# A decoder on eight cores: the order of VectorE's and ScalarE's work between the mixing layer's last norm and the unpacked layer

### Which function is being tuned?

```
x = layernorm(x + attention(x, Wqkv, Wout))
x = layernorm(x + mixing(x, ctx))              # softmax(q k^T) of ctx, applied to the columns of x
x = layernorm(x + ffn_fp4(x, ...))             # weights unpacked from 4 bits, silu gate, RMS norm
x = layernorm(x + linear_attention(x, ...))
x = layernorm(x + state_scan(ctx, z=x, ...))   # dt = softplus(...), 16 states, y *= silu(z)
x = layernorm(x + ffn(x, ...))
```

### Which lines change?

It moves instructions within two queues and adds or removes none.

On VectorE, `norm_write` of tile 2 and the first two stages of piece 14's unpacking go ahead of the wait for the exponential; they stood behind the minimum. And `norm_write` of tile 3 goes ahead of the first polynomial step; it stood behind it.

On ScalarE, the four copies of turned tokens to f_xT go ahead of the two logarithms and the four Relus; they stood behind them. They now follow the polynomial's start.

```
@@ scan_scalar
     nc.scalar.activation(k.s_poly[:], k.s_abs[:], ACT.Identity, scale=-1 / 4, bias=k.s_cut[:, 4:5]).then_inc(k.s_poly_ok, 1)
+    for f in range(NE):
+        plan.wait_full(act, ("xT2", f))
+        plan.released(nc.scalar.copy(k.f_xT[:, f, :], plan.psum(("xT2", f))), ("xT2", f))
     nc.scalar.activation(k.s_cut[:, 1:2], k.s_cut[:, 0:1], ACT.Ln, bias=1.0).then_inc(k.s_log_cut_ok, 1)
     act.wait_ge(k.s_over_ok, 1)
     nc.scalar.activation(k.s_log[:], k.s_log[:], ACT.Ln, bias=k.s_cut[:, 3:4]).then_inc(k.s_ln_ok, 1)
     for t in range(NE):
         plan.released(nc.scalar.activation(k.s_dt[:, t, :], plan.psum(("dt", t)), ACT.Relu,
                                            bias=k.s_small[:, t, TAPS + 1:TAPS + 2]), ("dt", t))
-    for f in range(NE):
-        plan.wait_full(act, ("xT2", f))
-        plan.released(nc.scalar.copy(k.f_xT[:, f, :], plan.psum(("xT2", f))), ("xT2", f))
     silu_gate(0)
@@ scan_vector
     mixed(2)
+    unpack(k, dve, UNPACK_SOFTPLUS, 0)
+    unpack(k, dve, UNPACK_SOFTPLUS, 1)
+    norm_write(k, dve, 1, 2, 2)
 
     dve.wait_ge(k.s_cut_ok, 1)
     dve.wait_ge(k.s_e_ok, 1)
     nc.vector.tensor_scalar(k.s_abs[:], k.s_exp[:], LN1P_CUT, None, ALU.min).then_inc(k.s_min_ok, 1)
-    norm_write(k, dve, 1, 2, 2)
-    unpack(k, dve, UNPACK_SOFTPLUS, 0)
-    unpack(k, dve, UNPACK_SOFTPLUS, 1)
     mixed(3)
+    norm_write(k, dve, 1, 3, 3)
     polynomial(0)
-    norm_write(k, dve, 1, 3, 3)
     polynomial(1)
     polynomial(2)
```

### What does the profiler show before the change?

How to read it: one execution, slowest core, us unless ns; L and a number is a source line. 1 busy time by engine, 2 the same in 40 slices (tenths; PEclk the granted TensorE clock), 3 DMA queues, 4 the chain that set the end, 5 groups by cost and what they waited for, 6 DMA issues and landing times.

```text
span 496.8 us, 7145 instructions; the slowest of 8 cores (493.2 to 496.8 us)
## 1 busy us (share of the span) xinstructions
PE 438.0 (88%) x2088; PEld 293.8 (59%) x2088; DVE 374.2 (75%) x556; ACT 253.6 (51%) x431; POOL 201.9 (41%) x154
## 2 busy tenths in 40 slices
PE   3789997999778999679999999996899677999995
PEld 2458886666656654334444444442678454999994
DVE  0648557998698789698999989997799666644643
ACT  1545346787346463939767977540235441335330
POOL 0026443887346212253554655657266271000001
PEclk9989998999898999879999999999699896999998
DMA  8900009544227504200000700000037030336301
GB/s 200 317 2 1 1 5 180 134 112 98 53 65 227 131 0 129 63 1 0 0 2 15 260 0 2 1 0 1 1 103 236 0 113 15 128 128 227 155 1 42
DMA packets 11669, 39.12 MB, mean 79 GB/s; under 512 B 2016, under 2 KB 2400, under 8 KB 10352
## 3 DMA queue, kind: packets, MB, share of 16 engines
q1 hardware_dynamic: 11632, 38.67, 26.9%
HBM read 38.14 MB, written 0.52 MB: 78 GB/s over the span
## 4 chain that ended last, share of the span: by engine, by line
PE 55%; DVE 20%; issue 12%; ACT 6%; POOL 3%; DMA 1%; DVEq 1%; SPq 0%; POOLq 0%; ACTq 0%
PE psum L968 16%; PE psum L109 7%; PE psum L110 7%; PE psum L111 7%; PE psum L365 3%; DVE s_state L1145 3%; ACT r_p L559 3%; PE psum L997 2%; DVE l_phi L1499 2%; PE psum L439 2%; DVE s_decay L1127 2%; PE psum L407 2%; DVE x L149 1%; PE psum L923 1%; DVE r_neg_max L666 1%
## 5 line engine op out<-in xcount | busy, mean ns | idle before, releaser
L968 PE MATMUL psum<-f_xT,f_w 128*128 128x512 f32 x176 | 81.4, 617 | 2.2 <-ACT f_xT L1095 2.2
L751 POOL TENSOR_TENSOR r_p<-r_p,r_inv_sum 128x768 f32<-128x768 f32 (+3 forms) x32 | 51.1, 1611 | 27.8 <-DVE r_inv_sum L685 27.1
L138 POOL TENSOR_TENSOR var_eps<-mean_var,ln_eps 128x1 f32<-128x1 f32 x20 | 9.7, 487 | 126.7 <-DVE mean_var L131 126.6
L968 PEld LDWEIGHTS psum<-f_xT,f_w 128*128 128x128 f32 x176 | 33.7, 196 | 43.3 <-issue 43.3
L1289 POOL TENSOR_TENSOR s_decay<-s_decay,s_u 128x1024 f32<-128x1024 f32 x16 | 34.9, 2180 | 46.4 <-DVE s_state L1145 32.5
L559 ACT ACTIVATE r_p<-psum,r_neg_max 128x384 f32<-128x384 f32 (+3 forms) x64 | 33.3, 528 | 30.5 <-DVE r_neg_max L666 17.8
L1107 ACT ACTIVATE s_decay<-s_dt,s_a 128x512 f32<-128x512 f32 x64 | 40.8, 711 | 9.3 <-DVE s_state L1145 9.1
L1297 POOL TENSOR_TENSOR s_y<-s_y,s_state 128x1024 f32<-128x1024 f32 x16 | 38.5, 2404 | 11.8 <-DVE s_state L1155 11.7
L982 PE MATMUL psum<-f_down,f_hT 128*128 128x512 f32 x88 | 39.3, 598 | 0.0
L1145 DVE TENSOR_TENSOR_SCAN s_state<-s_decay,s_state 128x1028 f32<-128x1028 f32 x16 | 37.1, 2317 | 0.7
L109 PE MATMUL psum<-w_xl,w_hi 128*128 128x256 f32 x128 | 36.5, 285 | 0.0
(11 more groups left out here) (202 smaller groups left out, 1094.6 us busy)
## 6 DMA issues: line engine op xcount, KB each, us to landing
w_raw<-in_w_chunks SPq DMA_DIRECT2D x8, 1536.0 KB, 7.5
f_words<-in_f_words SPq DMA_DIRECT2D x17, 512.0 KB, 5.3
f_scales<-in_f_scales SPq DMA_DIRECT2D x17, 256.0 KB, 5.4
r_raw<-in_wqkv SPq DMA_DIRECT2D x3, 1024.0 KB, 12.5
l_raw<-in_l_w SPq DMA_DIRECT2D x4, 768.0 KB, 8.8
x<-in_x SPq DMA_DIRECT2D x4, 256.0 KB, 5.9
r_raw_o<-in_wout SPq DMA_DIRECT2D x1, 1024.0 KB, 13.4
l_wo_raw<-in_l_wo SPq DMA_DIRECT2D x1, 1024.0 KB, 5.7
```

Source lines behind the costliest of these rows:

```text
L751: nc.gpsimd.tensor_tensor(p, p, k.r_inv_sum[:, u % 2, :, None].broadcast_to([P, 2, cols]), ALU.mult).then_inc(k.r_p_ok, 1)
L968: done = nc.tensor.matmul(plan.psum((what, t)), k.f_w[:, col:col + P], k.f_xT[:, c, :], start=c == 0, stop=c == NE - 1)
```

### How fast was the old version?

| what | us |
|---|---|
| two runs | 498.01, 548.98 |
| their median | 523.49 |
| the profiled execution, its own time | 498.61 |
| its span on core 2, the slowest | 496.8 |
| spans of the eight cores, 0 to 7 | 494.8, 495.4, 496.8, 495.5, 494.6, 493.2, 493.6, 494.1 |
| mean granted TensorE clock, core 2 | 0.949 of full |
| busy on core 2: TensorE, VectorE, ScalarE, GpSimd | 438.0, 374.2, 253.6, 201.9 |

### Faster or slower?

New time over old: 0.9972, so close to no change.

| | before | changed |
|---|---|---|
| median of the runs, us | 497.99 (42 runs) | 497.24 (43 runs) |
| ratio of the two, 95% interval | | 0.9972, 0.9961 to 0.9983 |
| the profiled execution, its own time, us | 498.61 | 495.43 |
| its spans, cores 0 to 7, us | in the table above | 493.4, 493.5, 492.6, 491.2, 493.7, 491.7, 493.6, 490.8 |

The change takes 1.4 us off (0.85 to 1.94, the ratio's interval times 498), within the 2% that counts as no change. 496.0 had been forecast from a profiled execution of 498.61, a gain of 2.55 us. The two profiled executions differ by 3.2 us, more than the kernels do: the one of the changed kernel is among its fastest (the lowest is 495.32), and the one of before lies 0.6 above its median.

A forecast was written before the change was run, and what follows sets the result against it. The chain of waits at the 200 to 217 us seam delays TensorE, and VectorE then waits for broadcasts. 2.32 + 0.12 + 0.11 = 2.55 us off 498.61 gives 496.0 us (53%); own range 495.0 to 497.3, with rivals 493.2 to 499.4.

The forecast's parts named there:

- 2.32 was forecast: Scan, 282 to 298 us: VectorE's three waits for TensorE's broadcasts on core 2 all go, 2.32 us.
- rival B: Scan waits: the 0.91 us waits are GpSimd's weighing's, or turn into it; only 0.7 us gained, 497.9 us; 14%.
- TensorE's further lead buys nothing: After TensorE's last down product: lead beyond the waits is lost, since GpSimd takes ScalarE's square only at 345.9.
- rival A: Gate product to the end: TensorE's lead reaches the end whole, 5.4 us, so 493.2 us; 10%.
- What was to be seen: Signs at seam and scan: var + eps near 0.2 us, gate product near 212.3, no broadcast waits, Relus done before combining.
- 0.12 from VectorE's own chain: Polynomial: sum 0.52 us earlier, three steps of 2.66, combining step of 2.29 ending 0.12 us earlier than before.
- 0.11 at the scan's start: Entry 0 of the scan: weighing waits for the product of u; gives 0.1 plus VectorE's 0.1, summed as 0.11 us.
- The term that was put at nothing: Stages after 350 us: no term in the 2.55 us sum.
- rival C: Stages after 350 us: one more full TensorE stretch at the lower clock costs 2.96 us, so 499.0 us; 15%.
- The other cores are no help: Other cores' ends: core 3 has only 1.5 us to recover and would end near 494.4, level with core 2.
- rival D: Seam: product or copies arrive late on the slowest core, polynomial 1.3 us later eats half the gain, 497.3 us; 8%.

The follow-up runs named there:

- VectorE alone: Changed kernel with ScalarE's copies put back behind the Relus; 143.60 us from exponentials to last residual, against 143.38 for the changed kernel once more.

### Why was the prediction right, and where its sizes were off?

**The place and the mechanism held.** What VectorE lost in the scan were broadcasts that came late because TensorE started late; VectorE's part of the change alone takes all of them away (1.96 us on the mean core, 2.40 on the slowest core of before against the slowest of after, where 2.32 was forecast). GpSimd's weighing, named in the earlier trace rows, was not the releaser: the entry now starts 0.75 us before such a weighing ends, so rival B is out. TensorE's further lead buys nothing, as said, against rival A: "VectorE alone" has over 1 us less of it and the same scan. What was to be seen was seen: var + eps 0.19, norm write 1.31 after the aggregation (1.3 forecast), gate product 3.7 to 3.8 behind it, Relus covered (1.2 us of slack; 0.9 forecast).

**The term "0.12 from VectorE's own chain" was too high.** From the last sum to the adding the change costs 0.69 us; by the prediction's steps it was 0.4 (three steps of 2.66 and a combining step of 2.29). The multiplications by D were to meet all three steps and met two, but behind the first step there is a gap of 0.47 us, on every core, where the norm write stood before. So it was 8.20 us from the first step to the combining one, not 7.98, and 2.34 for that one, not 2.29. Against that the earlier sum brings 0.70 in the pair of profiles (0.56 over the cores counted above, 0.52 forecast). Net, about 0 on the mean core.

**The term "0.11 at the scan's start" was 0.00.** Entry 0 comes 9.80 us after the adding in both kernels. The weighing waits for the product of u, which is VectorE's own, so nothing can be gained there but VectorE's lead.

**The term that was put at nothing is what comes after 350 us.** The sum takes the gain at the last residual for the gain at the end; only rival C speaks of the stages behind. Up to the last residual the mean core gained 1.97 and 1.79 us (145.17 against 143.20 and 143.38). But the part behind was longer in both profiles of the changed kernel, 150.86 and 150.76 against 150.27, so from the exponentials to the end it is 294.06 and 294.15 against 295.44: 1.4 and 1.3 us, which is what the time shows. The spans of the other executions bear this out. In those in which no core took 500 us, the mean of the eight spans is 492.8 in the changed kernel (43 executions) and 494.1 in the kernel before (10), again 1.4 less, give or take 0.2; the slowest core has 495.2 and 496.9. Whether the change itself lengthens the later stages, or the draws of the clock fell so, stays open, as said above.

**"The other cores are no help" held at the end, but not on the way.** The sum was made for core 2, whose last product drew a middling share of the lower clock; on core 2 of the changed kernel, with the same 5.40 us for the product, the gain up to the last residual was 2.21 (145.44 - 143.23). Before, the draw hardly mattered: a core with a late product (cores 3, 5 and 6: 5.5 to 6.0 us) had just so much less to wait for broadcasts (1.5 to 1.6 against 2.3), and the sum of the stretches was 145.0 to 145.5 on seven cores. (Core 4 drew none of the lower clock, had 1.5 us of waits all the same, and came to 144.5.) Now nothing swallows the draw: 142.9 to 143.2 where the product takes 5.1 to 5.4 us, 144.3 to 144.6 where it takes 6.4 to 6.7, and 141.7 on the one core where it took 3.70. On one core in the first profile and on three in the second the gain is only 0.6 to 0.9 us. That is the late product of rival D. But these cores are not the slowest at the end: from the exponentials on they take 294.4 to 294.9 us, and those with 4.3 to 4.4 in the table above 294.4 to 294.8. So its 497.3 us, though next to the measured 497.24, is near by chance.

**The base, and some luck.** The sum was taken from an execution of 498.61, whose kernel has a median of 497.99. From the median the same sum gives 495.4, so the forecast missed the 497.24 by 1.2 us and would have missed it by 1.8. The forecast gain of 2.55 us is nearly twice the measured 1.4.

**Rival C** had the right place: the clock behind the last residual moves cores by 149.2 to 151.8 us. It is a draw that the kernel before makes as well, and its mean was 0.5 to 0.6 us longer in both profiles of the changed kernel, which is a fifth of what the rival asked for. By the two cores above, each us more at the lower level costs 0.4 us there, as an estimate ((151.76 - 149.16) / (16.8 - 10.4)), less than the rival's 2.96 for a first gate product that ran nearly all at that level.

### What carries over to other kernels?

A wait late in a long overlapped stage can be cured at the seam where the other engine starts; up to the end of that stage the gain is the sum of the waits, and a lead beyond it is worth nothing. It need not all be left at the end of the kernel: compare whole spans over many executions before you take the one for the other. Read every core for a term that a clock draw can move: a wait absorbs the draw, and taking the wait away exposes it. When a copy goes ahead of other work in a queue, look at what it waits for: with a late producer the work behind it becomes the next wait. And look at single instructions before you trust the mean of a merged row: 1.14 us each was three of 0.6 to 0.8 us and one of 2.66.

### What did the runs show of the hardware?

The clock granted after a product that uses few rows is nearly always the lower one although TensorE is busy all the time: with 16 of 128 rows it fell in the next product on 93 of 96 cores (5.17 us on the core shown), with 80 rows on none of 16 (3.60 us). The Trainium skill, TensorE: Matmul & The Clock Gate, section What's actually happening, has activity lift the clock; the runs add that here it mattered how many rows the product before had used.

In the changed kernel the lower level came back in the same pattern 190 us later, according to what the clock had done at the last product (16 cores, table above). The kernel before has the same three lengths of the last part (149.2, 150.1 and 151.7 us), but not with the same draws.

The gap of 0.47 us ahead of the second polynomial step is named as a wait for VectorE's own write. It stays (0.46 us) when three of the D multiplications are moved away, but it is gone when one unpacking stage is put ahead of the last sum (three steps in 7.93 us without a break), and with three stages put there a gap of 0.43 us stands before the aggregation:

```profile
207.56 7.93 DVE L1193 SCALAR_TENSOR_TENSOR s_poly<-s_poly,s_abs 128x2048 f32<-128x2048 f32 x3
```

```profile
203.78 0.18 DVE L131 BATCH_NORM_AGGREGATE mean_var<-moments 128x2 f32<-128x6 f32 x1 [0.43 <-issue]
...
205.77 7.93 DVE L1193 SCALAR_TENSOR_TENSOR s_poly<-s_poly,s_abs 128x2048 f32<-128x2048 f32 x3
```

So it goes with the place in VectorE's queue and not with the data alone. Why was not found out.

Small operations of GpSimd depend on what VectorE does meanwhile: one number for each partition took 0.19 us beside an idle VectorE, 0.58 beside the unpacking (first row of GpSimd after), and 2.12 beside a polynomial step.
